# Nine of twelve down products split in fp32r, four of their low parts made by accumulating DMAs

## The edit

Chunks 2 to 10 of tiles 1 to 3 are split, and 5 to 10 of tile 4. Of these, chunks 2, 3, 7 and 8 of tiles 1 to 3 get the low part as follows: ScalarE writes the high part and, into the low buffer, the negated chunk rounded to fp32r; a GpSimd DMA then adds the fp32 chunk onto it. The low part of the down weights and, for tiles 2 to 4, the residual of layer one are also made by accumulating DMAs instead of VectorE. The residual of layer three and the mask are put ahead of the gating of their step on VectorE. Results of layers two to four are written in place into X, which frees a buffer; gate rows rotate through seven buffers, and the load of tile 3 waits for a buffer borrowed from it.

```diff
-SPLIT = (6, 7, 8, 9, 10)
+BY_DMA = ((),) + ((2, 3, 7, 8),) * 3 + ((),)
+BY_DVE = ((),) + ((4, 5, 6, 9, 10),) * 3 + ((5, 6, 7, 8, 9, 10),)
+SPLITS = [sorted(BY_DMA[t] + BY_DVE[t]) for t in range(len(TILES))]
...
# SyncE, gate rows
-                    if t > 0:
-                        sp.wait_ge(gated, (t - 1) * NE + e + 1)
+                    row = t * NE + e
+                    if row >= ROWS:
+                        sp.wait_ge(gated, row - ROWS + 1)
...
# GpSimd
+            def add_hidden(t):
+                pool.wait_ge(x_initial, t + 1)
+                pool.wait_ge(hidden, t + 1)
+                pool.dma_start(tile(X, t), layer0[t].F, accum_op=ALU.add).then_inc(h_added, 16)
+            def add_hidden_chunk(t, k):
+                n = TILES[t][1]
+                pool.wait_ge(hid_neg, count_of(BY_DMA, t, k))
+                pool.dma_start(h_lo[:, (split_count(t, k) - 1) % LAG, 0:n], act[:, k % 4, 0:n],
+                               accum_op=ALU.add).then_inc(hid_added[BY_DMA[t].index(k)], 16)
+            pool.wait_ge(wd_rounded, 2)
+            pool.dma_start(wd_lo[:, :], wd_sb[:, :], accum_op=ALU.add).then_inc(wd_split, 16)
+            for t in range(1, NT):
+                if t + 1 < NT:
+                    pool.wait_ge(init_scan, t + 1)
+                    seed(t + 1)
+                for k in range(NK):
+                    if k in BY_DMA[t]:
+                        add_hidden_chunk(t, k)
+                    if k == 5 and t + 1 < NT:
+                        add_hidden(t + 1)
...
# ScalarE: activate, round_hidden and their order
-                if old[0] >= 1 and old[1] in SPLIT:
-                    a.wait_ge(hid_lo, split_count(*old))
+                if old[0] >= 1 and old[1] in SPLITS[old[0]]:
+                    wait_low_part(a, *old)
...
                 nc.scalar.copy(h_hi[:, i, 0:n], act[:, k % 4, 0:n]).then_inc(hid_hi, 1)
+                if k in BY_DMA[t]:
+                    nc.scalar.mul(h_lo[:, i, 0:n], act[:, k % 4, 0:n], -1.0).then_inc(hid_neg, 1)
...
                 for k in range(NS):
+                    if k == GATES_AT:
+                        store_gates(t)
                     activate(t, k)
+                    if k - 1 in SPLITS[t]:
+                        round_hidden(t, k - 1)
...
-                    if k == GATES_AT:
-                        store_gates(t)
...
# VectorE
                 for k in range(NK):
+                    if t > 0 and k == MOD_AT[t] + 1:
+                        third_residual(t - 1)
+                    if t > 0 and k == RANK_AT[t] + 1:
+                        mask_rank(t - 1)
                     multiply(t, k)
-                    if t > 0 and k - 1 in SPLIT:
+                    if k - 1 in BY_DVE[t]:
                         split_hidden(t, k - 1)
...
-                        if k == 7:
+                        if k == 7 and t == 0:
                             first_residual(t + 1)
...
# TensorE: collect
-                if t == 0 or k not in SPLIT:
+                if k not in SPLITS[t]:
                     mm = whole_product(acc, wd_sb[:, i * P:(i + 1) * P], act[:, k % 4, :], n, first, last)
...
                     mm = split_product(acc, wd_hi[:, w], wd_lo[:, w], h_hi[:, i, :], h_lo[:, i, :], n, first, last,
-                                       before_lo=lambda: pe.wait_ge(hid_lo, count))
+                                       before_lo=lambda: wait_low_part(pe, t, k))
```

More of the change, by code:

```diff
@@ L40 @@
 SPLIT_BLOCKS = 2 * NS + NE
-SPLIT = (6, 7, 8, 9, 10)
+BY_DMA = ((),) + ((2, 3, 7, 8),) * 3 + ((),)
+BY_DVE = ((),) + ((4, 5, 6, 9, 10),) * 3 + ((5, 6, 7, 8, 9, 10),)
+SPLITS = [sorted(BY_DMA[t] + BY_DVE[t]) for t in range(len(TILES))]
+SPLIT_LIST = [(t, k) for t in range(len(TILES)) for k in SPLITS[t]]
 W1C = (3 * NS + 2 * NE) * P
 WARM = 7
[L48 to L52, removed]
+LATE = 3
+GATES_AT = 2
+MOD_AT, RANK_AT, LAST_AT = (4, 4, 4, 4, 4), (6, 6, 6, 6, 7), (8, 8, 8, 8, 9)
+SIGMOID_AT = (9, 9, 9, 9, 9)
+INITIAL_AT, SCALING_AT, ADD_AT, WEIGH_AT, HIDDEN_AT = (
+    (3, 1, 1, 1, 1), (4, 2, 2, 2, 2), (5, 3, 3, 3, 3), (5, 4, 4, 4, 4), (6, 6, 6, 6, 6))
+ROUND_X0_AT, SPLIT_X0_AT = (6, 6, 6, 6, 6), (8, 8, 8, 8, 8)
+ROUND_X1_AT, SPLIT_X1_AT = (8, 8, 8, 8, 8), (9, 9, 9, 9, 9)
 H_AT, XA_AT, XB_AT, XBT_AT = 3, 5, 6, 8
@@ L68 @@
         else:
-            USES += {MOD_AT: [f"mod{_t - 1}"], RANK_AT[_t]: [f"rank{_t - 1}"], LAST_AT[_t]: [f"last{_t - 1}"]}.get(_k, [])
-        if _k == SIGMOID_AT and _t + 1 < NT:
+            USES += {MOD_AT[_t]: [f"mod{_t - 1}"], RANK_AT[_t]: [f"rank{_t - 1}"], LAST_AT[_t]: [f"last{_t - 1}"]}.get(_k, [])
+        if _k == SIGMOID_AT[_t] and _t + 1 < NT:
             USES.append(f"logits{_t + 1}")
-        if _k == SIGMOID_AT and _t + 2 < NT:
+        if _k == SIGMOID_AT[_t] and _t + 2 < NT:
             USES += [f"f{_t + 2}", f"i{_t + 2}"]
-        if _k == SIGMOID_AT + 1 and _t + 2 < NT:
+        if _k == SIGMOID_AT[_t] + 1 and _t + 2 < NT:
             USES.append(f"c{_t + 2}")
@@ L101, in build @@
         w0_lo = sb("w0_lo", [P, 3 * P], F32R)
-        wd_hi = sb("wd_hi", [P, len(SPLIT) * P], F32R)
-        wd_lo = sb("wd_lo", [P, len(SPLIT) * P], F32R)
+        wd_hi = sb("wd_hi", [P, NK * P], F32R)
+        wd_lo = sb("wd_lo", [P, NK * P], F32R)
         Fb = sb("Fb", [P, T])
@@ L111, in build @@
         mask_H = sb("mask_H", [P, T])
-        post = sb("post", [P, 3 * T])
+        post = sb("post", [P, 2 * T])
         w0_sb = sb("w0_sb", [P, 3 * P])
@@ L117, in build @@
         XBT = sb("XBT", [P, T])
-        g_rows = sb("g_rows", [P, 6, T])
+        g_rows = sb("g_rows", [P, 5, T])
         cond_sb = sb("cond_sb", [P, P])
@@ L145, in build @@
         blank = Cb[:, 0:BANK // 2].bitcast(BF16)
-        x2, x3, um = (post[:, i * T:(i + 1) * T] for i in range(3))
-        xm, y = x3, um
+        xm, um = (post[:, i * T:(i + 1) * T] for i in range(2))
         w1_raw = post[:, 0:SPLIT_BLOCKS * P]
-        XB = um
-        gate_rows = [g_rows[:, e, :] for e in range(6)] + [w3_sb[:, P + i * T:P + (i + 1) * T] for i in range(2)]
-        assert B * RANK == T and SPLIT_BLOCKS * P <= 2 * T
+        XB = X[:, TILES[LATE][0]:TILES[LATE][0] + T]
+        gate_rows = [g_rows[:, e, :] for e in range(5)] + [w3_sb[:, P + i * T:P + (i + 1) * T] for i in range(2)]
+        ROWS = len(gate_rows)
+        assert B * RANK == T and SPLIT_BLOCKS * P <= 2 * T == 2 * TILES[LATE][1]
         class Layer0:
@@ L214, in build @@
         hid_hi, hid_lo = sem("hid_hi"), sem("hid_lo")
+        hid_neg = sem("hid_neg")
+        hid_added = [sem(f"hid_added{i}") for i in range(max(map(len, BY_DMA)))]
+        h_added = sem("h_added")
         x0_rounded, x0_split = sem("x0_rounded"), sem("x0_split")
@@ L263, in split_count, with count_of, wait_x1, wait_low_part @@
         def split_count(t, k):
[L265 to L270, removed]
+            return SPLIT_LIST.index((t, k)) + 1
+        def count_of(table, t, k):
+            return sum(len(chunks) for chunks in table[:t]) + table[t].index(k) + 1
+        def wait_x1(eng, t):
+            if t < 2:
+                eng.wait_ge(x1_ready, t + 1)
+            else:
+                eng.wait_ge(h_added, 16 * (t - 1))
+        def wait_low_part(eng, t, k):
+            if k in BY_DMA[t]:
+                eng.wait_ge(hid_added[BY_DMA[t].index(k)], 16 * t)
+            else:
+                eng.wait_ge(hid_lo, count_of(BY_DVE, t, k))
         block = ctx.enter_context(nc.Block())
@@ L286, in _ @@
             for t in range(2, NT):
-                sp.dma_start(tile(X, t), tile(xT, t)).then_inc(x_in[t], 16)
+                if t != LATE:
+                    sp.dma_start(tile(X, t), tile(xT, t)).then_inc(x_in[t], 16)
             for t in range(NT):
@@ L295, in _ @@
                 for e in range(NE):
-                    if t > 0:
-                        sp.wait_ge(gated, (t - 1) * NE + e + 1)
-                    elif e >= 6:
-                        wait_filled(sp, ("xa", "xb")[e - 6])
-                    sp.dma_start(gate_rows[e][:, 0:n], at[e * n:(e + 1) * n].partition_broadcast(P)).then_inc(
+                    row = t * NE + e
+                    if row >= ROWS:
+                        sp.wait_ge(gated, row - ROWS + 1)
+                    elif row >= 5:
+                        wait_filled(sp, ("xa", "xb")[row - 5])
+                    sp.dma_start(gate_rows[row % ROWS][:, 0:n], at[e * n:(e + 1) * n].partition_broadcast(P)).then_inc(
                         gates_in[e], 16)
+                if t == 0:
+                    wait_filled(sp, "xbT")
+                    sp.dma_start(tile(X, LATE), tile(xT, LATE)).then_inc(x_in[LATE], 16)
                 if t > 0:
                     wait_drained(sp, f"last{t - 1}")
-                    sp.dma_start(tile(outT, t - 1), y[:, 0:TILES[t - 1][1]]).then_inc(y_out, 16)
+                    sp.dma_start(tile(outT, t - 1), tile(X, t - 1)).then_inc(y_out, 16)
             for h, c in END_PIECES:
                 sp.wait_ge(end_y, h + 1)
```

(101 more changed lines are left out.)

## The program it belongs to

```python
x = x + gated_scan(x, cond)     # sigmoid gates, cumulative products and sums over 32 steps
x = x + moe(x, cond)            # the layer around the change
x = x + modulated_linear(x, cond)
x = x + low_rank_adapted(x, cond)

def moe(x, t):
    shared = sum((silu(x @ s_w1[e].T) * (x @ s_w3[e].T)) @ s_w2[e].T for e in range(2)) / 2
    s = sigmoid(concat(x, t) @ W_router.T); top 2 of s + router_bias -> gates (8 experts)
    routed = sum(gelu(x @ r_w1[e].T) @ r_w2[e].T * gates[:, e:e+1] for e in range(8))
    return (shared + routed) / 4
```

## Baseline

| what | value |
|---|---|
| time, median of 3 (lowest to highest) | 255.81 us (254.98 to 255.87) |
| profiled execution: its own time / span | 255.76 / 253.8 us |
| TensorE busy | 239.7 us (94%) |
| VectorE busy | 197.6 us (78%) |
| ScalarE busy | 143.8 us (57%) |
| GpSimd busy | 10.7 us (4%) |
| granted TensorE clock, mean | 0.98 of full |
| whole down products (L852, acc), 128x512 pieces | 122, 592 ns each as recorded |
| split down products (L846, acc), three kinds | 35 each, 390 to 395 ns each as recorded |
| gate rows, 512 KB each, issue to landing | 6.5 us (median of 18) |
| stores of a tile's output, 512 KB | 2.6 us (median of 3) |

### Profiler output for the unedited kernel

The page is one execution under the profiler, slowest core; times in us unless marked ns, Lnnn a source line. Parts: engine busy times, 40 slices in busy tenths (PEclk is TensorE's granted clock), DMA queues, the critical chain, the costliest instruction groups (busy, mean ns, idle before and its releaser), DMA issues.

```text
span 253.8 us, 2593 instructions
## 1 busy us (share of the span) xinstructions
PE 239.7 (94%) x863; PEld 152.2 (60%) x863; DVE 197.6 (78%) x293; ACT 143.8 (57%) x179; POOL 10.7 (4%) x36
## 2 busy tenths in 40 slices
PE   7839799999999999999999999999999999999885
PEld 2334256664675658886755568877556587655443
DVE  2796989679997999799979869969466689737463
ACT  2938458999453476895522668855233596433331
POOL 7700000000000000000000000000000000000000
PEclk9965999999999999999999999999999999999999
DMA  6970062000049401000494020001950020091021
GB/s 183 396 293 0 1 224 89 24 0 0 3 112 376 178 0 41 4 0 0 106 374 189 0 83 0 3 0 52 376 239 0 4 83 0 3 289 41 0 83 44
DMA packets 9164, 24.69 MB, mean 97 GB/s; under 512 B 1344, under 2 KB 2368, under 8 KB 9024
## 3 DMA queue, kind: packets, MB, share of 16 engines
q1 hardware_dynamic: 8832, 24.26, 26.5%
q10 hardware_dynamic: 288, 0.27, 0.3%
q0 software_dynamic: 32, 0.00, 0.0%
HBM read 22.31 MB, written 2.23 MB: 97 GB/s over the span
## 4 chain that ended last, share of the span: by engine, by line
PE 82%; DVE 12%; ACT 3%; issue 2%; DVEq 0%; ACTq 0%
PE pair L846 31%; PE acc L852 18%; PE pair L852 12%; PE acc L846 8%; PE pair L942 5%; PE pair L874 3%; PE pair L967 1%; DVE act L666 1%; PE acc L972 1%; DVE act L669 1%; DVE fp L556 1%; ACT act L408 1%; DVE h_lo L677 1%; PE pair L1052 1%; ACT L449 1%
## 5 line engine op out<-in xcount | busy, mean ns | idle before, releaser
L408 ACT ACTIVATE act<-pair 128x1024 f32<-128x1024 f32 (+1 forms) x60 | 51.7, 862 | 74.8 <-PE pair L846 69.0
L852 PE MATMUL acc<-act,wd_sb 128*128 128x512 f32 x122 | 58.5, 592 | 0.0
L666 DVE TENSOR_TENSOR act<-act,g_rows 128x1024 f32<-128x1024 f32 (+1 forms) x30 | 30.2, 1008 | 27.2 <-ACT act L408 24.9
L846 PE MATMUL pair<-xs_hi,w_hi 128*128 128x512 f32 x112 | 48.7, 504 | 0.8 <-DVE w_lo L604 0.5
L846 PE MATMUL pair<-xs_hi,w_lo 128*128 128x512 f32 x112 | 36.2, 392 | 0.0
L846 PE MATMUL pair<-xs_lo,w_hi 128*128 128x512 f32 x112 | 35.9, 390 | 0.0
L852 PEld LDWEIGHTS acc<-act,wd_sb 128*128 128x128 f32 x122 | 23.0, 189 | 17.7 <-issue 14.9
L846 PEld LDWEIGHTS pair<-xs_hi,w_hi 128*128 128x128 f32 x112 | 20.4, 189 | 18.7 <-issue 13.1
L669 DVE SCALAR_TENSOR_TENSOR act<-pair,act 128x1024 f32<-128x1024 f32 (+1 forms) x20 | 20.1, 1003 | 5.9 <-PE pair L846 3.3
L846 PEld LDWEIGHTS pair<-xs_hi,w_lo 128*128 128x128 f32 x112 | 21.0, 188 | 6.0 <-issue 1.7
L846 PEld LDWEIGHTS pair<-xs_lo,w_hi 128*128 128x128 f32 x112 | 21.0, 188 | 4.8
(11 more groups left out here) (167 smaller groups left out, 332.6 us busy)
## 6 DMA issues: line engine op xcount, KB each, us to landing
g_rows<-gates_dram SPq DMA_DIRECT2D x18, 512.0 KB, 6.5
g_rows<-gates_dram SPq DMA_DIRECT2D x12, 256.0 KB, 4.1
w_sb<-gates_dram SPq DMA_DIRECT2D x6, 512.0 KB, 9.2
X<-xT SPq DMA_DIRECT2D x3, 512.0 KB, 10.3
outT<-post SPq DMA_DIRECT2D x3, 512.0 KB, 2.6
w_sb<-w SPq DMA_DIRECT2D x1, 1088.0 KB, 9.5
post<-w SPq DMA_DIRECT2D x2, 512.0 KB, 6.0
w_sb<-gates_dram SPq DMA_DIRECT2D x4, 256.0 KB, 4.7
```

The source lines that it names most:

```text
L408: nc.scalar.activation(act[:, k % 4, 0:n], ps[:, 0:n], ACT.Silu if k < NS else ACT.Gelu).then_inc(read, 1)
L666: nc.vector.tensor_tensor(h, h, gate_rows[e][:, 0:n], ALU.mult).then_inc(gated, 1)
L846: mm = nc.tensor.matmul(ps[:, c], w, x[:, c], start=first and w is w_hi and x is x_hi, stop=last and x is x_lo)
L852: mm = nc.tensor.matmul(ps[:, c], w, x[:, c], start=first, stop=last)
```

## Timing with the edit

The edit cost 4.4% of the run time.

The changed kernel took 267.01 us (median of 4, 265.93 to 268.18) against 255.84 us; the ratio is 1.0435, with a 95% interval of 1.0391 to 1.0479. The profiled execution has a span of 264.2 us against 253.8, so 10.4 us more.

A forecast was written before the change was run, and what follows sets the result against it. The prediction took TensorE to bound the kernel: 255.8 - 4.4 (splits) - 1.2 (last tile's gatings) + 3 (DMA waits) = 253.2 us, put at 252.7 as part of the wait may be hidden; range 248.0 to 259.0.

The forecast's parts named there:

- That TensorE's own instructions and the waits before them set the time: Second full tile: TensorE busy 54.96 of 55.00 us, so only its instructions or a wait before them move the time.
- Four more splits a tile worth 1.4 us: Down products, three tiles: split chunk 1.37 us against 1.72 whole, 0.35 less each; with the last tile's, 4.4 us.
- The DMA starts near 8.4 us after the tile's gates are transposed and is needed 6 us later: Chunk two's low part: DMA starts near 127 us, TensorE needs it about 133.2, leaving 6 us.
- A DMA of 6 to 9 us, hence a wait of 0 to 3 us for chunk 2 and about 3 us in all: Accumulating DMA beside gate rows: 6 to 9 us; TensorE waits about 1 us a tile, 3 us in all.
- Less than 1 us for chunk 3: TensorE's wait for chunk three's low part by accumulating DMA: less than 1 us.
- Chunks 7 and 8 have time: Low parts of chunks seven and eight by accumulating DMA: they have time; no wait was priced.
- Putting residual and mask ahead of the gatings gains 1.2 us in the last tile: Last tile's chain: gatings of 0.69 and 0.54 us move behind third residual and mask, saving about 1.2 us.
- The strongest case to the other side: Accumulating DMAs take 10 us or more beside gate rows, TensorE waits 4 us a tile: about 262; slower had chance 0.23.
- Its third part: In the slower case, ScalarE waits for the same DMA before reusing the buffer and falls behind for chunk six.
- The rival: Posed with the experiments, no chance given: nine splits, ScalarE's extra passes or VectorE's new order cost the time.

## Looking back

### Why the prediction was wrong

A split down product is made of three fp32r products on a high and a low part; the low parts of chunks 2, 3, 7 and 8 of each tile of 1024 tokens came from an accumulating DMA, one that adds what it reads onto what is there.

The main cause of the slower time is one wait. In each tile of 1024 TensorE stood idle for 3.1, 4.4 and 3.5 us before the product on the low part of chunk 2, because the accumulating DMA that made it took 9.1, 10.8 and 10.4 us to land beside the loads of the gate rows. With the low parts of chunks 2 and 3 made by VectorE instead, and all nine splits and the other DMAs kept, the kernel took 251.07 us instead of 267.01.

- **That TensorE's own instructions and the waits before them set the time** held. The three tiles grew by 14.2 us (the start and the last tile became 1.9 us shorter each), and these two cover it. In tile 2, say: four splits less (-1.4), the wait (+4.4), and the pieces behind it at half clock (1.22, 2.56 and 1.88 us where such a piece takes 0.45, 1.37 and 1.36 at full clock, +2.5) come to 5.5; measured 5.1.
- **Four more splits a tile worth 1.4 us** held. With the gate rows of tiles 2 and 3 loaded only 64 columns wide, these tiles took 1.7 and 1.3 us less than before the change.
- **The DMA starts near 8.4 us after the tile's gates are transposed and is needed 6 us later** held: in tile 2 it started at 128.84 with the gates transposed at 120.50, and TensorE was ready for it at 135.3. Only the latency failed.
- **A DMA of 6 to 9 us, hence a wait of 0 to 3 us for chunk 2 and about 3 us in all** is the step that failed. It was taken from a gate row's 6.5 us, the median of 18. The trace of the kernel before already held a slower case of the same size: the last two of each tile's eight rows, in buffers borrowed from w_sb, landed in 9.2 us in the median:

```profile
w_sb<-gates_dram SPq DMA_DIRECT2D x6, 512.0 KB, 9.2
```

The DMA landed in 9.1 to 10.8 us, and since the slack was 6.0 to 6.9 us, every microsecond above it was a microsecond of TensorE: 11.2 us of waits instead of 3. The cause is the sharing and not the accumulation as such: with the gate rows of tiles 2 and 3 loaded only 64 columns wide the same DMA landed in 4.6 and 5.0 us and TensorE did not wait for it. DMA: Bandwidth & Descriptors, of the Trainium skill, says under "Issuing engines are not separate DMA queues" that transfers from all issuing engines end up interleaved on the same 16 DMA engines. The trace agrees: the DMA share in the stretch of the slow DMA was 1.04, and 0.58 with the narrow rows.

- **No price was set for what idleness does to TensorE.** After the waits of 3.1, 4.4 and 3.5 us the granted clock stood at 0.50, the lower of its two levels (1.2 of 2.4 GHz), for 3.3, 4.7 and 6.2 us. With zeros multiplied during the wait the clock stayed at 1.00 and the time fell to 264.39 us, so this was worth about 2.6 us (4.5 us over the three tiles in the profiled executions), less than the 7.4 us by which the products behind the waits are longer there. One part of the difference is read: the next low part, of chunk 3, was late as well and took 1.8 us of new waits. TensorE: Matmul & The Clock Gate, of the Trainium skill, describes under "HAM oscillation" this same pair, a wait for a DMA and then products at half clock; the trace agrees with 0.50 and 1.00.
- **Less than 1 us for chunk 3** held, but only because the wait for chunk 2 came first: its DMA took 8.9, 10.3 and 9.4 us, and with the zeros multiplied before it TensorE waited 0.5 to 0.7 us for it.
- **Chunks 7 and 8 have time** held but for one wait of 0.3 us in tile 3, where fewer projections stand between them; with no gate rows in flight their DMAs landed in 4.5 to 4.6 us.
- **Putting residual and mask ahead of the gatings gains 1.2 us in the last tile** held: the last tile took 34.06 us instead of 35.98, and TensorE's idle time in it fell from 5.1 to 3.9 us. The rest is TensorE's own time, with the one more split of 512 columns (about 0.2) in it; the two were not run apart.
- **A gain that was missed:** the start, up to the gates of the first tile of 1024, is 1.9 us shorter. ScalarE now stores the transposed gates at 27.58 us instead of 30.72, ahead of an activation, and TensorE's wait of 1.3 us for it is gone. This was read from the two traces and not tried alone, and part of the 1.9 us is the clock's: it stood at 0.50 for 6.8 us near the start, against 10.2 before. With the narrow rows and with the zeros, where it stood there for 10.2 us too, the start was 1.5 and 1.0 us shorter than before.
- **The strongest case to the other side** had been named with its mechanism (DMAs of 10 us beside the gate rows, waits of 4 us), at 262 us and with a chance of 0.23. The DMAs and TensorE's waits came as it says. Its third part did not: ScalarE never waited for such a DMA before it reused a buffer; ahead of chunk 6 it waited 7.1 us in tile 2, for TensorE's products, and the DMA had landed 3.9 us before these were done. What it lacked was the half clock. The range ended at 259 although that very case lay above it.

The rival, that nine splits and ScalarE's added passes themselves cost too much, fell: with all of them kept and only the gate rows narrowed, tiles 2 and 3 took 1.7 and 1.3 us less than before the change. VectorE has a limit of its own, though: making the low parts of chunks 2 and 3 there (251.07 us) gained nothing over leaving these chunks whole (250.49 us). Of the 5.3 us by which the span of the 250.49 us kernel is shorter than that of the kernel before (256.02 us), the traces put 2.2 in the three tiles, where two more splits each were priced at 2.1 in all, 1.3 in the start and 1.9 in the last tile; no run tried these parts one by one.

### What to carry to other kernels

A transfer put into the path of TensorE must be priced by its latency in the very stretch where it runs, with what else is in flight there, and the slack compared with that number and not with the quiet one. Where the slack is short, such a transfer belongs between the bulk loads (4.5 us here) and not beside them (9 to 11 us). The median of a burst hides the rows that start late in it. A wait of TensorE of several microseconds can cost more than its length: here products behind waits of 3.1 to 4.4 us ran at half clock. But what the clock gives back is only what the next late input does not take.

### What the runs showed of the hardware

- An accumulating DMA of 512 KB from SBUF to SBUF, issued from GpSimd, landed in 4.5 to 4.6 us in all six cases of the changed kernel away from the gate rows, where a plain store of that size to HBM took 2.6 us in the kernel before. Beside the gate rows all six took 8.9 to 10.8 us. Its issue held GpSimd for 0.85 us.
- The gate rows paid too: over all 24 rows of 512 KB the mean from issue to landing was 8.1 us, against 6.3 where VectorE made the low parts of chunks 2 and 3 and the rows used the same buffers (7.1 in the kernel before). The slowest row of each tile took 12.4 to 14.7 us, against 8.4 to 9.0 there (9.1 to 9.9 before).
- TensorE's clock was at 0.50 behind idle times of 3.1 to 4.4 us, and at 1.00 when 14 matmuls of zeros (3.19 us) filled most of the same wait.
